# A five-stage token model in one launch: the order of preparatory work at four stage boundaries

### Which function is being tuned?

```python
h = tok_ref(x, ...)                                  # chunk tower: 64 sequences x 256 tokens -> 64 features
h = h + attn0(layernorm(h), ...)                     # windows of 64, 8 heads of 8, relative bias
h = h + ffn0(layernorm(h), ...)                      # mixture of 8, one softmax gate per position:
#   feat = mean(x, axis=0); w = softmax(feat @ Wr + br)
#   h = relu(bn(x @ W1 + b1)); h = relu(bn(h @ W2 + b2)); y = h @ Wo + bo; out = sum_e y_e * w_e
h = h + attn1(layernorm(h), ...)                     # windows of 64, 8 heads, relative bias
h = h + ffn1(layernorm(h), ...)                      # mixture of 8, the two largest gates of each token:
#   logits = xn @ Wr + br; w = softmax(top2(logits)); y = sum_e w_e * (gelu(xn @ W1_e + b1_e) @ W2_e + b2_e)
return h
```

### What does the change do?

At the start of the first attention: GpSimd issues the first three loads ahead of its memsets and takes the powers one turn earlier; VectorE takes the columns of the later weights ahead of the first pair and its padding memsets behind the first pair's statistics; TensorE takes the transposes for the columns first. Gates: the function is cut into parts, and the chain up to the softmax is put ahead of the first block's statistics, copies and transposes. Second attention: the steps of its first pairs that lie within the first mixture are taken about one block earlier. Last mixture: loads and statistics of its first block are taken one turn earlier, and the transposed copy, logits, the two largest and the tanh at named stages of the last pair.

```diff
 def drain(steps, beside=None):
-    for k, last in steps:
+    for k, last, stage in steps:
+        if (k, stage) in beside:
+            beside.pop((k, stage))()
         if last and k in beside:
             beside.pop(k)()
...
# first attention, GpSimd
                 pool.wait_ge(sem("feat0"), 1)
+                for p in range(AHEAD):          # AHEAD = 3
+                    load(p)
                 for u in range(4):
                     nc.gpsimd.memset(kst[u][:, :, :], 1.0).then_inc(sem("ones"), 1)
-                in_order(ORDER0["POOL"], {"load": load, ...}, NPR, {2: lambda: later.powers(pool)})
+                in_order(ORDER0["POOL"], {"load": load_rest, ...}, NPR, {1: lambda: later.powers(pool)})
...
# first attention, VectorE (the memsets of va become pads())
-                in_order(ORDER0["DVE"], stages, NPR, {2: lambda: later.columns(dve, tchunk), 3: lambda: later.scales(dve),
+                later.columns(dve, tchunk)
+                in_order(ORDER0["DVE"], stages, NPR, {2: pads, 3: lambda: later.scales(dve),
                                                    4: lambda: later.folded(dve, tchunk)})
...
# first attention, TensorE
-                in_order(ORDER0["PE"], stages, NPR, {0: lambda: later.turned(pe, tchunk), 1: lambda: later.products(pe, tchunk)})
+                later.turned(pe, tchunk)
+                in_order(ORDER0["PE"], stages, NPR, {1: lambda: later.products(pe, tchunk)})
...
# first mixture, SyncE
+            if b == NBLK - 2:
+                advance(ahead, 3)
             if b == NBLK - 1:
-                advance(ahead, 5)
+                advance(ahead, 2)
...
# first mixture, GpSimd
+            if b == NBLK - 4:
+                advance(ahead, 2)
             if b == NBLK - 3:
-                advance(ahead, 2)
-            if b == NBLK - 2:
                 advance(ahead, 1)
+            if b == NBLK - 1:
+                advance(ahead, 3)
...
# first mixture, VectorE
+        gate.vector(dve)
         for b in range(2):
             stats(b, 0)
             stats(b, 1)
             moments(b)
             if b == 0:
                 att.bias_turned(dve)
-                gate.vector(dve)
+                gate.vector_spread(dve)
...
-                if p == 1 and b == NBLK - 2:
+                if p == 1 and b == NBLK - 3:
                     advance(ahead, 2)
-                if p == 1 and b == NBLK - 1:
-                    advance(ahead, 1)
-                if p == 2 and b == NBLK - 1:
-                    advance(ahead, 2)
+                if p == 3 and b == NBLK - 2:
+                    advance(ahead, 3)
...
# first mixture, ScalarE
+        gate.scalar(act)
         turned(0)
-        gate.scalar(act)
...
-                if b == NBLK - 1:
-                    advance(ahead, (1, 1, 2, 1)[p])
+                if b >= NBLK - 2:
+                    advance(ahead, ((0, 0, 1, 1), (2, 0, 1, 1))[b - NBLK + 2][p])
...
# first mixture, TensorE
+        gate.tensor(pe)
         att.turn_bias(pe)
+        gate.tensor_spread(pe)
         turn(0)
-        gate.tensor(pe)
+        gate.tensor_corr(pe)
...
-                if b == NBLK - 1:
-                    advance(ahead, 1)
+                if b >= NBLK - 2:
+                    advance(ahead, ((0, 0, 1, 1), (1, 0, 1, 1))[b - NBLK + 2][p])
         third(NBLK - 1, NPAIR - 1)
-        advance(ahead, 1)
         tail(NBLK - 1)
...
# the three last stages
-                drain(steps, {33: lambda: f1.early_loads(sp)})
+                drain(steps, {32: lambda: f1.early_loads(sp)})
...
-                drain(steps, {33: next(last)})
+                drain(steps, {32: next(last), (34, ("finish", 1)): next(last)})
...
-                drain(steps, {34: next(last)})
+                drain(steps, {(34, ("E2", 0)): next(last), (34, ("E1", 1)): next(last)})
...
-                drain(steps, {34: next(last), 35: next(last)})
+                drain(steps, {34: next(last), (35, ("T1", 1)): next(last)})
```

### What did one profiled run look like?

How to read it: one execution, slowest core, us unless ns; L and a number is a source line. 1 busy time by engine, 2 the same in 40 slices (tenths; PEclk the granted TensorE clock), 3 DMA queues, 4 the chain that set the end, 5 groups by cost and what they waited for, 6 DMA issues and landing times.

```text
span 2005.8 us, 46841 instructions
## 1 busy us (share of the span) xinstructions
PE 1650.4 (82%) x18592; PEld 812.9 (41%) x18592; DVE 1405.9 (70%) x3447; ACT 925.4 (46%) x1322; POOL 808.9 (40%) x1041
## 2 busy tenths in 40 slices
PE   2878883777777857989869999999998789999997
PEld 1534452445544533434324444444444322222222
DVE  3466484777778844666479999999998356665664
ACT  0045101444444523545437777777676444444443
POOL 0058344677777743433334334333442122222220
PEclk9889895899999988989959999999999889999999
DMA  3000012555555521111133333333334000000000
GB/s 72 1 0 0 16 69 66 158 157 158 151 152 157 166 56 22 37 33 39 46 109 111 112 112 112 107 105 110 98 110 110 8 12 22 22 22 21 22 17 16
DMA packets 166635, 146.17 MB, mean 73 GB/s; under 512 B 92127, under 2 KB 145554, under 8 KB 166418
## 3 DMA queue, kind: packets, MB, share of 16 engines
q1 hardware_dynamic: 152724, 132.47, 23.3%
q0 software_dynamic: 9216, 9.50, 1.8%
q10 hardware_dynamic: 4478, 1.22, 0.3%
HBM read 70.72 MB, written 71.31 MB: 71 GB/s over the span
## 4 chain that ended last, share of the span: by engine, by line
PE 39%; DVE 15%; issue 3%; DMA 2%; ACT 1%; POOL 1%; SPq 1%; DVEq 0%; POOLq 0%
PE wide L2629 6%; DVE a_mx L913 6%; PE back L2656 6%; PE back L1128 4%; PE wide L2298 3%; PE wide L2286 3%; PE wide L2311 3%; DVE wide L910 2%; PE wide L2639 2%; PE wide L1093 2%; DMA a_qst<-slots 2%; DVE a_m L926 2%; PE wide L1061 1%; PE wide L1101 1%; DVE f_act L2512 1%
## 5 line engine op out<-in xcount | busy, mean ns | idle before, releaser
L913 DVE TENSOR_REDUCE a_mx<-wide 128x4 f32<-128x1024 f32 x256 | 309.4, 1219 | 10.7 <-PE wide L1061 6.2
L996 ACT ACTIVATE a_pr<-wide 128x1024 f32<-128x1024 f32 x256 | 262.2, 1024 | 107.9 <-PE wide L1108 66.3
L2512 DVE TENSOR_TENSOR f_act<-f_act,wide 128x1024 f32<-128x1024 f32 x128 | 156.1, 1219 | 127.1 <-ACT f_act L2571 104.2
L2571 ACT ACTIVATE f_act<-wide,w_f1b 128x1024 f32<-128x1024 f32 x128 | 139.5, 1116 | 63.6 <-PE wide L2629 63.4
L821 POOL TENSOR_TENSOR a_parts<-a_rest,a_parts 128x512 bf16<-128x512 f32 x32 | 36.8, 1150 | 319.4 <-ACT a_parts L970 319.4
L2194 DVE SCALAR_TENSOR_TENSOR f_act<-wide,f_nt,f_gate 128x512 f32<-128x512 f32 x128 | 90.2, 746 | 84.4 <-PE wide L2298 84.3
L1128 PE MATMUL back<-a_pr,a_va 128*32 128x256 f32 x2048 | 143.0, 398 | 6.5 <-DVE a_hout L946 6.4
L2629 PE MATMUL wide<-f_xT,w_f1w 64*128 64x512 f32 x512 | 147.1, 652 | 0.0
L2656 PE MATMUL back<-f_act,w_f1w 128*64 128x512 f32 x512 | 138.1, 618 | 0.4 <-DVE f_act L2512 0.4
L1061 PE MATMUL wide<-a_kst,a_qst 48*128 48x256 bf16 x1024 | 103.8, 284 | 41.8 <-DMA a_qst<-slots 27.7
L2248 ACT ACTIVATE f_act<-wide,f_t,f_s 128x512 f32<-128x512 f32 x128 | 92.7, 774 | 80.4 <-PE wide L2286 80.4
(11 more groups left out here) (423 smaller groups left out, 3592.4 us busy)
## 6 DMA issues: line engine op xcount, KB each, us to landing
slots<-a_parts SPq DMA_DIRECT2D x128, 192.0 KB, 3.9
a_kst<-slots SPq DMA_DIRECT2D x128, 192.0 KB
a_qst<-slots SPq DMA_DIRECT2D x128, 192.0 KB
slots<-a_parts SPq DMA_DIRECT2D x128, 128.0 KB, 3.0
slots<-a_parts SPq DMA_DIRECT2D x128, 64.0 KB, 2.8
f_hin<-h_attn SPq DMA_DIRECT2D x32, 256.0 KB, 3.2
h_tower<-lg SPq DMA_DIRECT2D x16, 256.0 KB, 2.0
a_hin<-h_tower POOLq DMA_DIRECT2D x32, 128.0 KB, 5.6
```

The source lines that it names most:

```text
L913: nc.vector.tensor_reduce(mx[g % 2][:, t, :, 2 * c:2 * c + 2], f, AX.X, ALU.max) \
L996: nc.scalar.activation(pr[g % 2][:, s, :, :].rearrange("p h n -> p (h n)"), banks(tchunk), ACT.Exp).then_inc(sem("p"), 1)
L2512: nc.vector.tensor_tensor(act2[e % 2][:, :, :], act1[e % 2][:, :, :], pg[:, :, :], ALU.mult) \
L2571: nc.scalar.activation(act1[e % 2][:, :, :].rearrange("p q n -> p (q n)"), ph[e % 2][:, :, :].rearrange("p q n -> p (q n)"), ACT.Gelu, bia ...
```

### How long did it take before?

| stretch, us of the span | what runs | TensorE busy | VectorE busy | ScalarE busy | GpSimd busy | granted clock |
|---|---|---|---|---|---|---|
| whole span | | 82% | 70% | 46% | 40% | 0.929 |
| 300 to 350 (50 us) | first attention begins | 18.97 | 24.57 | 5.70 | 22.68 | 0.50 |
| 400 to 800 (400 us) | first attention, then gates and first mixture | 296.23 | 281.52 | 169.94 | 262.33 | 0.92 |
| 1000 to 1050 (50 us) | second attention begins | 31.86 | 38.58 | 13.50 | 17.30 | 0.57 |
| 1100 to 1500 (400 us) | second attention | 372.48 | 388.55 | 288.58 | 164.09 | 1.00 |
| 1550 to 1600 (50 us) | second attention ends | 37.81 | 15.47 | 25.55 | 8.06 | 0.85 |

### Did it help?

The edit saved 1.5% of the run time.

The changed kernel takes 1977.16 us (median of 4 runs, 1974.23 to 1982.71), the kernel before 2009.57 us; the ratio is 0.9852, 95% interval 0.9826 to 0.9878. The forecast was 1975 us, 1962 to 1990. The profiled executions span 2005.8 us before and 1972.2 us now. TensorE is busy for 1650.4 us before and 1646.6 us now: of the 33.6 us between the spans about 4 are TensorE's work, the rest is waiting that went away.

What follows compares the result with a forecast made beforehand. Chains of waits were taken to set the time at four transitions, though TensorE is busy 82% of the span. Gains 13.5 + 9 + 6 + 8 = 36.5 us take 2010.9 to about 1975 us, 8 in 10 between 1962 and 1990.

Steps and rivals of the forecast that it cites:

- Gates: First mixture's gate chain: started first, it runs beside block 0's load and normalisation; about 9 of 9.75 us gained.
- Last mixture: Start of the last mixture: normalised block and gate weights prepared within the pair, against 13 us of waits; gain 8 us.
- First attention: Start of the first attention: two VectorE waits, 17.7 us, nearly vanish and about 4 us come back; gain 13.5 us.
- the 4 us: First attention's start: about 4 us return through paddings behind the first statistics and GpSimd's memsets before the first normalisation.
- Second attention: Start of the second attention: first pair prepared one block earlier, so the scores' 5.54 us wait shrinks; gain 6 us.
- the same in-order stalls are only moved by it: First mixture's last blocks: preparing the second attention's first pair earlier moves in-order stalls without adding any; gain taken 6 us.
- The way to slower: Early steps hold ScalarE and TensorE several us each, keeping TensorE's clock lower: about 2020 us; slower by over 1%: 0.02.

### Why was the prediction right, and where it missed?

**The main cause.** The kernel became 1.5% faster (2009.57 to 1977.16 us) because at four places between stages the engines no longer stand still for work that could have been done earlier. Put back one at a time, and measured by the ratio to the kernel before (0.9852 for the changed kernel), the gates cost about 9 us (0.9897), the last mixture's preparation 12 (0.9910), the first attention's start 4 (0.9874) and the second attention's early steps 3 (0.9869), 28 of the 30 us that the ratio gives. Each of these differences is uncertain by about 8 us, so by the times alone the 4 and the 3 could be nothing, and that the sum fits so well is partly luck. The stretches of the traces, which give 10.0, 8.9, 6.8 and 4.3 us, are sharper: with a part in place its stretch repeats within 0.7 to 2.0 us over the kernels run here, and with the part put back it goes 11.4, 10.5, 6.6 and 2.9 us up. TensorE's busy time fell by 4 us only, so it is waiting and not work that went.

**The time, 1975 us forecast and 1977.16 measured: close, but by two terms too high and two too low.**

- **Gates: forecast 9, measured 10.0 us; right.** The gate chain (the first mixture's work from the feature sums to the softmax) had started behind the first block's normalisation, 9.75 us after TensorE's first work. Now it starts with TensorE's first work, and the bias transposes lie in its waits. With the old order of the gates alone put back, the first relu came 31.2 us behind the feature sums; in the changed kernel 19.8. The forecast had kept 0.75 of the 9.75 us back; none of it was lost, and from the chain's first matmuls to the first relu it takes 14.06 us now where it took 14.30. With the old order put back the relu comes 1.4 us later than in the kernel before, which has that order too: in that execution TensorE's mean granted clock is 0.51 (1.2 GHz) for the first block's first matmuls, which take 2.08 us; before and in the changed kernel it is 1.00 (2.4 GHz) and they take 1.13 us. So the order of the gates doesn't settle the clock there, and the 10.0 us owe it some tenths at most.
- **Last mixture: forecast 8, measured 8.9 us in the trace (10.5 by the trace with the part put back); right, a little low.** TensorE's two stands of 6.3 and 6.7 us, for the first block's normalised tokens and for its gate weights, are gone. The price was named too: the tanh holds ScalarE for 3.4 us ahead of the last exponentials, and the transposes behind it wait 2.3 us.
- **First attention: forecast 13.5, measured 6.8 us; the mis-sized term.** The prediction let two waits of VectorE, 17.7 us, for TensorE's transposes and GpSimd's powers, go and only about 4 us of them come back, with the padding memsets put where VectorE was idle and GpSimd's memsets still ahead of the first normalisation. The step that failed is the 4 us: the waits went, but 10.9 us came back. 6.2 of them are a collision: VectorE's small bf16 copies for the bias, which before lay behind its own paddings, now meet GpSimd's memsets. One 64x64 copy took 8.59 us and held up the columns, the first statistics and the first normalisation, which began 19.3 us behind the tower's last operation instead of 15.5. With the same ones written by the idle ScalarE the copy took 0.18 us, the normalisation began after 13.0 us and the stretch to the first maxima fell from 46.7 to 40.5 us (the kernel took 1973.2 us, too near to 1977.16 to tell them apart by time). 2.3 us are the fourth load, which was overlooked: the first maxima stand behind the statistics that wait 4.6 us for it, and with four loads ahead instead of three as well the stretch fell to 38.2 us. The last 2.4 us lie within the 4 that were allowed for.
- **Second attention: forecast 6, measured 4.3 us in the trace and 2.9 by the trace with the part put back.** The wait of 5.5 us for the stacks shrank to 0.25 as forecast. The step that failed is that preparing the first pair one block earlier would cost nothing in the first mixture's blocks, as "the same in-order stalls are only moved by it": there are five such stops of ScalarE in the last two blocks where there were four, and the two blocks take 35.9 us with the early steps, 33.7 with them put back and 34.4 in the kernel before. So 5.8 us are won at the end and 2.2 paid in the blocks against the kernel with them put back, 5.5 and 1.4 against the kernel before.
- **The way to slower did not come.** It had the early steps hold up the in-order streams and keep TensorE at its lower clock, with about 2020 us. The stalls it named are there, 2.2 us in the last blocks of the first mixture and 2 to 3 us at the tanh, but each is less than half of what it buys, and the mean granted clock rose from 0.929 to 0.936 in the profiled executions.
- **What stays open.** 3.6 us of the spans' difference lie in no part of the change, 0.9 of them at the tower's end, ahead of all of it. Another 0.1 lies between the first maxima and the feature sums, 1.6 within the second attention and 1.0 behind the first gelu. Over the eight traces the tower's end moves by 5 us, and the unchanged stretches of the first and of the second attention by 5 us each, so these are taken for scatter; that is not shown by a run of its own. Open is also why the copy was held already before GpSimd's first memset.

The two misses, 6.7 us too much at the first attention and 1.7 at the second, were mostly made up by 1.0 at the gates, 0.9 at the last mixture and the 3.6 us outside: 33.6 us between the spans against 36.5 forecast, so the closeness is partly luck.

### What carries over to other kernels?

At a boundary between stages, look which engine's stream has work that needs nothing of the stage before (weights, gates, loads, paddings), and start the longest chain of it first; here four such reorderings gave 1.5% without taking away any work. Before moving small copies in time, look what the other engines do there: a VectorE copy of 0.18 us took 8.59 us next to 7 us of GpSimd's memsets. A step put early into an in-order stream buys its wait and costs a stop in the stream that it enters; count the stops.

### What was not expected of the hardware?

A 64x64 bf16 copy of VectorE took 8.59 us while GpSimd issued three loads and ran four memsets (299.37 to 308.92 us): it began at 300.37 and ended 0.04 us behind the last memset, so it was not let through between two memsets. Without GpSimd's memsets it took 0.18 us, beside loads that were still being issued; why it was held already 1.5 us before the first memset shows (301.86) stays open. A load being issued may hold it as well: in the kernel before the same copy took 0.48 us and ended at 308.79, with GpSimd's two load issues (308.78). But in the two kernels with the ones on ScalarE it was not held by them. VectorE's own fp32 padding memsets were not held: in the kernel before they ran beside GpSimd's, 0.91 us each as in the changed kernel, where GpSimd was idle or at other work. The Trainium skill, SBUF — State Buffer, section "Who interferes with whom", says that a VectorE instruction with at most one SBUF input outside the two-port modes does not contend with GpSimd; these memsets, which have no input, agree with it.

ScalarE filled the four key stacks (128x2048 bf16 each) in 7.30 us, GpSimd in 7.06: for a fill, the idle engine was as good as the usual one.
